# Attention in a language-model tower: four weightings of a step in one burst, five probability buffers

### Which function is being tuned?

```python
energy = jnp.einsum('bhqd,bhkd->bhqk', q, key_mix)           # first
att = jax.nn.softmax(energy, axis=-1) / jnp.sqrt(jnp.float32(e))
out = jnp.einsum('bhql,bhld->bhqd', att, v)
...
scores = jnp.einsum('bhqd,bhkd->bhqk', q, k) / math.sqrt(D)  # second
scores = jnp.where(causal, scores, NEG_INF)
attn = jax.nn.softmax(scores, axis=-1)
y = jnp.einsum('bhqk,bhkd->bhqd', attn, v)
...
attn = jnp.einsum('bhqd,bhkd->bhqk', q, k)                   # third
attn = jax.nn.softmax(jnp.nan_to_num(attn), axis=-1)
attn = attn.reshape(bsz, NH, 2, seq_len, seq_len)
attn = attn[:, :, 0] - lambda_full * attn[:, :, 1]
ctx = jnp.einsum('bhqk,bhkd->bhqd', attn, v)
```

### What was edited?

The weighting of a step's four key blocks is no longer spread over its slots (two, four, six and eight slots behind the first exponentials). It stands as one loop at the last of these places, behind the first two score tiles of the next step. The wait for the copy of the step before stands ahead of the loop, and each block keeps its wait for its own exponentials. `pt` has five block buffers instead of three. Nothing else changes.

```diff
--- before.py
+++ after.py
@@ -802,7 +802,7 @@
     R = 4
     SLOTS = 8
     LAG = SLOTS + 6
-    PT = 3
+    PT = 5
     LOADS = 16 * 2 * len(pairs)
     NORMS = NC4 if subs == 2 else 2
 
@@ -821,8 +821,8 @@
         return (s, i) if 0 <= s < T else None
 
     def weigh_at(g):
-        s, i = divmod(g - LAG - 2, SLOTS)
-        return (s, i // 2) if 0 <= s < T and i % 2 == 0 else None
+        s, i = divmod(g - LAG - SLOTS, SLOTS)
+        return s if 0 <= s < T and i == 0 else None
 
     def copy_at(g):
         s, i = divmod(g - LAG - SLOTS, SLOTS)
@@ -977,20 +977,21 @@
                                 mm = nc.tensor.matmul(score[e % 3][:, lo:lo + P], k["identb"][:], k["mask_kq"][:],
                                                       start=False, stop=True)
                             mm.then_inc(scored, 1)
-                    if weigh_at(g):
-                        t, kt = weigh_at(g)
+                    if weigh_at(g) is not None:
+                        t = weigh_at(g)
                         b, u = divmod(t, U)
                         c = u // subs
-                        unit = 4 * t + kt
-                        lo = q_from(kt)
-                        if kt == 0 and t:
+                        if t:
                             pe.wait_ge(ctx_copied, t)
-                        pe.wait_ge(taken, score_at["exp", t, 2 * kt + 1, 1] + 1)
-                        for l in range(4):
-                            mm = nc.tensor.matmul(ctx[VP * l:VP * l + VP, lo:S],
-                                                  vals[:, b * TPB + kt, (4 * c + l) * VP:(4 * c + l + 1) * VP],
-                                                  pt[:, unit % PT, l, lo:S], start=kt == 0, stop=kt == TPB - 1)
-                        mm.then_inc(probs_used, 1)
+                        for kt in range(TPB):
+                            unit = 4 * t + kt
+                            lo = q_from(kt)
+                            pe.wait_ge(taken, score_at["exp", t, 2 * kt + 1, 1] + 1)
+                            for l in range(4):
+                                mm = nc.tensor.matmul(ctx[VP * l:VP * l + VP, lo:S],
+                                                      vals[:, b * TPB + kt, (4 * c + l) * VP:(4 * c + l + 1) * VP],
+                                                      pt[:, unit % PT, l, lo:S], start=kt == 0, stop=kt == TPB - 1)
+                            mm.then_inc(probs_used, 1)
                     if rows_at(g) is not None:
                         t = rows_at(g)
                         e = score_at["rows", t]
```

### What does the profiler show before the change?

How to read it: one execution, slowest core, us unless ns; L and a number is a source line. 1 busy time by engine, 2 the same in 40 slices (tenths; PEclk the granted TensorE clock), 3 DMA queues, 4 the chain that set the end, 5 groups by cost and what they waited for, 6 DMA issues and landing times. The chain is left out here.

```text
span 3829.5 us, 37744 instructions
## 1 busy us (share of the span) xinstructions
PE 2862.4 (75%) x10248; PEld 1326.6 (35%) x10249; DVE 2457.6 (64%) x3021; ACT 1920.8 (50%) x2352; POOL 857.6 (22%) x620
## 2 busy tenths in 40 slices
PE   7588888888888887985785399466878962099992
PEld 4233333333333332223443277221212231055650
DVE  3599999999999996755653122364545444066663
ACT  1499999999999994651342022124445500011110
POOL 1134344434353432000000300300000000600006
PEclk9699999999999998886886599567778765599995
DMA  2400000000000002211413111133222004311113
GB/s 75 137 23 0 0 0 9 0 0 0 0 9 0 0 0 34 50 27 29 91 44 104 33 36 36 42 74 43 31 30 27 2 3 101 117 39 42 42 39 82
DMA packets 136195, 138.91 MB, mean 36 GB/s; under 512 B 26068, under 2 KB 125363, under 8 KB 136096
## 3 DMA queue, kind: packets, MB, share of 16 engines
q1 hardware_dynamic: 118736, 112.13, 12.8%
q0 software_dynamic: 10496, 24.57, 2.1%
q10 hardware_dynamic: 6864, 1.00, 0.2%
HBM read 88.48 MB, written 48.76 MB: 36 GB/s over the span
## 5 line engine op out<-in xcount | busy, mean ns | idle before, releaser
L749 PE MATMUL mk_total<-mk_buf,ident 128*128 128x512 f32 x2304 | 1056.6, 605 | 212.0 <-ACT mk_buf L612 180.2
L749 PEld LDWEIGHTS mk_total<-mk_buf,ident 128*128 128x128 f32 x2304 | 421.0, 190 | 845.7 <-issue 422.7
L605 ACT ACTIVATE mk_buf<-keys,tab 128x1024 f32<-128x1024 f32 x576 | 678.7, 1226 | 1.9 <-PEq L488 1.9
L661 DVE SCALAR_TENSOR_TENSOR mk_lowest<-mk_buf,tab,mk_lowest 128x1024 f32<-128x1024 f32 x480 | 616.2, 1284 | 20.1 <-DVE mk_lowest L661 17.9
L1080 DVE TENSOR_REDUCE a_top<-a_slot 128x2 f32<-128x1024 f32 (+3 forms) x384 | 419.4, 1118 | 273.8 <-PE a_slot L953 216.9
L1032 ACT ACTIVATE a_pt<-a_score 128x512 f32<-128x512 f32 (+3 forms) x768 | 375.5, 562 | 349.1 <-PE a_score L974 236.2
L672 DVE SCALAR_TENSOR_TENSOR mk_buf<-mk_buf,tab,mk_snap 128x1024 f32<-128x1024 f32 x384 | 489.2, 1275 | 4.6 <-DVE mk_snap L669 3.7
L716 POOL TENSOR_TENSOR mk_buf<-mk_buf,mk_neg_max 128x2048 f32<-128x2048 f32 x96 | 435.7, 4560 | 0.1
L612 ACT ACTIVATE mk_buf<-mk_buf 128x2048 f32<-128x2048 f32 x192 | 365.9, 1906 | 59.1 <-DVE mk_buf L672 59.0
L1575 PE MATMUL m_e_hid<-m_w,m_e_xrT 96*128 x960 | 360.8, 499 | 0.7 <-issue 0.5
L974 PE MATMUL a_score<-a_qs,a_ks 75*128 75x512 bf16 (+4 forms) x768 | 260.8, 403 | 99.2 <-DMA a_qs<-a_top_rows 65.6
(11 more groups left out here) (273 smaller groups left out, 3113.2 us busy)
## 6 DMA issues: line engine op xcount, KB each, us to landing
m_w<-in_moe_w SPq DMA_DIRECT2D x32, 576.0 KB, 20.9
a_qs<-q_pieces SPq DMA_DIRECT2D x252, 64.0 KB, 3.0
a_ks<-k_pieces SPq DMA_DIRECT2D x252, 64.0 KB, 3.0
m_rows_in<-mk_zeros SPq DMA_DIRECT2D x30, 384.0 KB, 4.7
m_e_xr<-m_rows_in SPq DMA_DIRECT2D x120, 96.0 KB, 1.9
m_rows_out<-m_e_y SPq DMA_DIRECT2D x120, 96.0 KB, 1.6
q_pieces<-p_piece SPq DMA_DIRECT2D x72, 96.0 KB, 1.9
k_pieces<-p_piece SPq DMA_DIRECT2D x48, 96.0 KB, 1.9
```

Source lines behind the costliest of these rows:

```text
L605: nc.scalar.activation(buf[:, par, j, :], keys[:, ch, :], ACT.Square, scale=column(0, ch, g * G + j), bias=column(1, ch, g * G + j)).then_ ...
L661: nc.vector.scalar_tensor_tensor(out=out, in0=buf[:, par, j, :], scalar=column(2, ch, g * G + j), in1=lowest[:] if j else snap[:], op0=ALU ...
L749: mm = nc.tensor.matmul(total[par][:, w:w + 512], k["ident"][:], buf[:, par, j, w:w + 512], start=j == 0, stop=False)
```

### How fast was the old version?

| quantity | before |
|---|---|
| median of three runs (lowest, highest) | 3809.29 us (3804.56, 3818.1) |
| profiled execution, its time | 3831.27 us |
| profiled execution, its span | 3829.5 us |
| mean granted PE clock | 0.855 |
| busy share PE, PEld, DVE, ACT, POOL | 75%, 35%, 64%, 50%, 22% |
| 1545 to 1685 us, in the first attention: PE, DVE, ACT busy; clock | 126.58, 100.34, 89.24 of 140 us; 0.95 |
| 2000 to 2140 us, with parts of the causal one: PE, DVE, ACT busy; clock | 74.02, 56.59, 24.98 of 140 us; 0.66 |
| 2700 to 2800 us, in the third attention: PE, DVE, ACT busy; clock | 82.67, 53.82, 47.72 of 100 us; 0.78 |

### What did the forecast say?

PE and ACT were taken to share the bound, passing score buffers to each other. The terms summed as 3809 + 43 + 7 + 24, about 3883 us; likeliest 3880 us, range 3795 to 3945.

### What happened to the run time?

The edit cost 2.4% of the run time.

The changed kernel takes 3903.11 us (median of four runs, 3899.96 to 3908.93) against 3811.19 us (3804.56 to 3818.1) for the kernel before: a ratio of 1.0243, with a 95% interval of 1.022 to 1.0266, so 92 us slower. The profiled executions differ less, with spans of 3829.5 and 3898.2 us, because the profiled one of before took 3831.27 us and lay above its median.

What follows compares the result with a forecast made beforehand.

Steps and rivals of the forecast that it cites:

- ACT is left without scores in the burst: Unmasked steps: PE makes no scores during the burst, so a step takes about 14.2 us against 13.03; 36 steps, 43 us.
- the causal ones: The twelve causal steps, whose burst is narrower: 7 us taken for ACT's loss there.
- PE's wait for the top rows: Weightings no longer lie ahead of scores needing the top rows; less lead adds 0.5 us a step, 24 us.
- Fewer switches save PE 0.3 to 0.4 us each: PE's visits for weightings: three switches fewer a step, giving back 58 us if PE alone set the pace.
- The strongest way to the other side: PE paces nearly everywhere, also at half clock, ACT's gap absorbed; most of 58 us return, 3755 us; chance of faster 0.15.
- Five buffers instead of three cannot help: Probability buffers: five give no help in the burst, since scores, not probabilities, are missing.

### Why was the prediction right about the direction, and what it missed?

The main cause of the 92 us is that the weightings were PE's filler. (A weighting is the product of a block of 128 keys' probabilities with the values, a copy is ACT's taking of the finished context out of PSUM, once a step.) In each step PE must pause while ACT issues four small transfers of softmax sums, and at each sequence's end while DVE computes reciprocals. Spread out, a weighting lay in each pause. As a burst, the four of a step back to back, they leave the pauses empty, mostly 1.5 to 2 us long. Behind most of them the granted clock of PE falls from 2.4 to 1.2 GHz, in the third attention for about 10 us in an undisturbed step (one without a sequence's end or a wait for a transfer), in the first for 0 to 7 us, and for that time PE at half speed paces the step. That the half clock costs the time and not the pause, the changed kernel shows itself: with pauses of 1.61 and 1.69 us and full clock a step took 13.7 us, with 1.61 us and a mean clock of 0.79 it took 16.07 us, and with 1.82 us and a clock of 0.72 18.00 us. With idle matmuls put into the first pause, the one at ACT's transfers, and the burst unchanged, the kernel took 3857.76 us instead of 3903.11 and the clock in the third attention rose from 0.67 to 0.84; with the second pause filled too it took 3841.68 us. In ratios to the kernel before: 1.0243, then 1.0109, then 1.0054. Without any burst, with only the first weighting moved out of its pause, the kernel lost about 41 us (ratio 1.0107).

- Direction and total. Forecast was a slower kernel of 3880 us (3795 to 3945), measured were 3903. The direction had one right reason, ACT's wait for the burst; that the sum came near was luck, since more than half of the loss was in a term that it did not have, and two of its terms were too large or had the wrong sign.
- ACT is left without scores in the burst, said the prediction, and loses 1.2 us on each of 36 unmasked steps, 43 us, and 7 us on the causal ones. The mechanism is in the trace: ACT waits 2.6 us for the burst at full clock (3.8 to 5.6 us where the clock is low). Its size was too large. With the clock kept up by filler, an undisturbed step took 13.6 us, where 14.2 were forecast and 13.0 measured before: 0.6 us, not 1.2. Half of the error is a slip of the sum: 7.4 us to the end of the transfers' issue, 5.9 us of exponentials and 0.6 us for the top rows are 13.9 us, not 14.2. The rest is the copy, put at 3.9 us behind the step's last exponential; in the trace it starts 3.6 us behind it. In the causal attention the term was too small, 7 us on 12 steps: an undisturbed step took 11.9 us with filler and 10.9 to 11.1 before. Of the 92 us some 20 remain with both pauses filled (ratio 1.0054), and this term is the best candidate for them; the idle matmuls' own cost is in that number too.
- The step that failed is the one that was missing: the prediction kept the clock as it was. It counted the 2.4 us for which ACT issues transfers in ACT's time alone and did not ask what PE does meanwhile: with its three score buffers full PE stands idle, and half clock follows. That was worth about 1.0243 - 1.0109, or 51 us, at the sums transfers, and 1.0109 - 1.0054, or 21 us, at the sequence ends. The undisturbed step of the third attention took 18.0 us, and 13.6 us with the first pause filled.
- PE's wait for the top rows (the maxima, which a transfer brings into `qs`) was forecast to grow by 24 us, because less work lies ahead of it. It shrank: in all three attentions from 123.9 us (20 times) to 54.5 us (27 times). With the first pause filled, and the clock up again, the wait was back at 113.2 us, so the likely reason is the half clock: slower work ahead of the wait hides more of the transfer. It is not shown, for with the first weighting alone moved the clock was 0.72 and the wait still 103.8 us. It fits the steps of the third attention that contain such a wait, which lost little (the ninth took 20.8 us before and 21.0 changed), while most steps between them lost 2.5 to 5 us.
- Fewer switches save PE 0.3 to 0.4 us each, said the prediction, and are not on the path. The burst's 32 matmuls hold PE for 3.57 us at full clock against four visits of 1.00 us, which is 0.43 us a step, or 0.14 us for each of the three switches that are gone; what a visit costs ahead of its first matmul no run separates. And with one sums transfer instead of four, so that ACT's issue is short, the undisturbed step took 12.1 us with the burst and 12.3 us without. So the gain exists, but is seen only where no pause is uncovered. The strongest way to the other side, a kernel at 3755 us paced by PE, did not come: PE has pauses, and the burst uncovers them.
- Five buffers instead of three cannot help: right. With the weightings left spread, five buffers gave 3817.03 against 3817.04 us.

The Trainium skill, page "TensorE: Matmul & The Clock Gate", section "A second HAM failure mode: psum-queue depth-cycling", tells of a kernel whose PE idles briefly between groups of matmuls, often enough that the clock swings between its two levels. The traces show such a swing here: one pause of 1.5 to 2 us in a step, and half clock behind most of them.

### What carries over to other kernels?

Work that an engine can do at several places is worth most where the engine would otherwise stand still; before batching such work to save switches, list the pauses that it now fills. For PE an empty pause can cost more than its length: filling one of 1.8 us took an undisturbed step of the third attention from 18.0 to 13.6 us. So it is to be priced with the clock behind it. Where the pause has a cause that can be removed, as four transfer issues on ACT that one transfer replaces, that is the better change: it took the kernel before from 3817.04 to 3763.98 us.

### What did the runs show of the hardware?

- Idle matmuls made a kernel faster: 360 more matmuls, 45 us less time, with nothing else changed but the wait of the added matmuls for a copy that was long done.
- The clock can fall behind short pauses. Ahead of the fp32 matmuls at the end of the first sequence, 1.78 us of empty PE were followed by half clock (four matmuls took 3.60 us in the kernel with the first pause filled); with two idle fp32 matmuls in that pause 0.49 us stayed empty, and the four took 1.95 us.
- It does not always fall. In the changed kernel pauses of 1.61 and 1.69 us were followed by full clock (steps of 13.69 and 13.73 us), and another of 1.61 us, in the same attention, by half clock (16.07 us).
- ACT's issue of four transfers of one row each held it for 2.4 us, and one transfer of four rows for 0.56 us; the exponential behind them waited 1.7 to 2.0 us in the one case.
